# Four gated layers on one core: x and a quarter of the context ahead of nine constants, one root over four tiles, tanh later

### What is the reference?

```python
def _layernorm(x, axis=-1, eps=1e-05):
    m = jnp.mean(x, axis=axis, keepdims=True)
    v = jnp.var(x, axis=axis, keepdims=True)
    return (x - m) / jnp.sqrt(v + eps)
# layer 0: query = layernorm(x), key = value = ctx_2048
scores = jnp.einsum('bhqd,bhkd->bhqk', q, kj) * SCALE
scores = jnp.where(causal[None, None], -jnp.inf, scores)
...
out = out * (s / new_s) * exp_old + jnp.einsum('bhqk,bhkd->bhqd', exp_c / new_s, vj)
```

### What does the change do?

The transfers are issued in another order: x's first piece, two constants (consts, ident), the rest of x, the first context quarter, nine constants, the second context quarter. Pool takes variance and power of four tiles in one instruction each, and waits for two constants there; VectorE waits for four roots at a time. TensorE and ScalarE wait for the nine other constants after the transposes and copies of the first stage, and ScalarE's tanh of the gates stands there too.

```diff
-            for dst, name in ((ident, "ident"), (ident_bf, "ident_bf"), (causal_bf, "causal_bf"), (anti, "anti"),
-                              (consts, "consts"), (gates, "gates"), (ones3, "ones3")):
+            for dst, name in ((consts, "consts"), (ident, "ident")):
+                sp.dma_start(dst[:, :], a[name]).then_inc(sem("load.first"), 16)
+            for i in range(1, 4):
+                sp.dma_start(x[:, 4 * i:4 * i + 4, :], xr[:, 4 * i:4 * i + 4, :]).then_inc(sem(f"load.x{i}"), 16)
...
+            load_ctx(0)
+            for dst, name in ((ident_bf, "ident_bf"), (causal_bf, "causal_bf"), (gates, "gates"), (anti, "anti"),
+                              (ones3, "ones3")):
                 sp.dma_start(dst[:, :], a[name]).then_inc(sem("load.const"), 16)
             sp.dma_start(lower[:, :, :], a["lower"]).then_inc(sem("load.const"), 16)
...
-            load_ctx(0)
             load_ctx(1)
             stage_attention(sp, 0, 0, KR)
...
-            pool.wait_ge(sem("load.const"), 16 * 11)
-            deviations(0)
+            pool.wait_ge(sem("load.first"), 32)
+            for t in range(0, NT, 4):
+                pool.wait_ge(sem("stats"), t + 4)
+                wait(pool, sem("ln.rstd"), t)
+                TT(var_eps[:, :], mv[:, t:t + 4, 1], consts[:, 1:2].to_broadcast([P, 4]), ALU.add).then_inc(sem("ln.var"), 4)
+                pool.wait_ge(sem("ln.var"), t + 4)
+                TT(rstd[:, t:t + 4], var_eps[:, :], consts[:, 0:1].to_broadcast([P, 4]), ALU.pow).then_inc(sem("ln.rstd"), 4)
+            pool.wait_ge(sem("load.const"), 16 * 9)
...
-            act.wait_ge(sem("load.const"), 16 * 11)
-            act.activation(tg[:, :], gates[:, :], ACT.Tanh).then_inc(sem("tg"), 1)
-
             for t in range(NT):
                 act.wait_ge(sem("front.tr"), t + 1)
...
+            act.wait_ge(sem("load.const"), 16 * 9)
+            act.activation(tg[:, :], gates[:, :], ACT.Tanh).then_inc(sem("tg"), 1)
...
-                    dve.wait_ge(sem("ln.rstd"), t // 2 * 2 + 2)
+                    dve.wait_ge(sem("ln.rstd"), 4 * q + 4)
...
-            pe.wait_ge(sem("load.const"), 16 * 11)
+            pe.wait_ge(sem("load.first"), 32)
 
             for t in range(NT):
                 pe.wait_ge(sem("xn"), t + 1)
...
                 op.then_inc(sem("front.tr"), 1)
+            pe.wait_ge(sem("load.const"), 16 * 9)
```

More of the change, by code:

```diff
@@ L147, in build @@
         mv = sb("mv", [P, NT, 2])
-        var_eps = sb("var_eps", [P, 2])
+        var_eps = sb("var_eps", [P, 4])
         rstd = sb("rstd", [P, NT])
@@ L427, in _ @@
             load_ctx(0)
+            for dst, name in ((ident_bf, "ident_bf"), (causal_bf, "causal_bf"), (gates, "gates"), (anti, "anti"),
+                              (ones3, "ones3")):
+                sp.dma_start(dst[:, :], a[name]).then_inc(sem("load.const"), 16)
+            sp.dma_start(lower[:, :, :], a["lower"]).then_inc(sem("load.const"), 16)
+            sp.dma_start(idw[:, :, :, :], a["idw"]).then_inc(sem("load.const"), 16)
+            for dst, name in ((tri, "tri"), (moe_c, "moe_c")):
+                sp.dma_start(dst[:, :], a[name]).then_inc(sem("load.const"), 16)
             load_ctx(1)
@@ L581, in body @@
                     pool.wait_ge(sem("stats"), NT * L + t + 2)
-                    if not (first and L == 0):
-                        pool.wait_ge(sem("ln.rstd"), NT * L + t)
-                    if first and L:
+                    pool.wait_ge(sem("ln.rstd"), NT * L + t)
+                    if first:
                         pool.wait_ge(sem("xn"), NT * L)
-                    TT(var_eps[:, :], mv[:, bass.ds(t, 2), 1], consts[:, 1:2].to_broadcast([P, 2]), ALU.add
+                    TT(var_eps[:, 0:2], mv[:, bass.ds(t, 2), 1], consts[:, 1:2].to_broadcast([P, 2]), ALU.add
                        ).then_inc(sem("ln.var"), 2)
                     pool.wait_ge(sem("ln.var"), NT * L + t + 2)
-                    TT(rstd[:, bass.ds(t, 2)], var_eps[:, :], consts[:, 0:1].to_broadcast([P, 2]), ALU.pow
+                    TT(rstd[:, bass.ds(t, 2)], var_eps[:, 0:2], consts[:, 0:1].to_broadcast([P, 2]), ALU.pow
                        ).then_inc(sem("ln.rstd"), 2)
```

### What did one profiled run look like?

The page is one execution under the profiler, slowest core; times in us unless marked ns, Lnnn a source line. Parts: engine busy times, 40 slices in busy tenths (PEclk is TensorE's granted clock), DMA queues, the critical chain, the costliest instruction groups (busy, mean ns, idle before and its releaser), DMA issues.

```text
span 886.0 us, 15903 instructions
## 1 busy us (share of the span) xinstructions
PE 746.5 (84%) x4539; PEld 491.4 (55%) x4539; DVE 587.8 (66%) x1356; ACT 415.0 (47%) x904; POOL 354.7 (40%) x588
## 2 busy tenths in 40 slices
PE   3999795998785379898999969899998699999980
PEld 2455453554342156696788748466667365666650
DVE  5799797677775967874322365688887766444445
ACT  3466565666572013441377645576675133333320
POOL 6000453455446633237467652312122760433440
PEclk9999999999997579958999989899999899999995
DMA  6354309999205892044445354000004221223208
GB/s 211 118 156 156 98 13 279 309 294 312 63 1 217 328 319 70 20 201 150 144 146 153 94 166 141 22 20 21 18 1 156 97 89 48 85 85 89 77 34 284
DMA packets 90651, 117.00 MB, mean 132 GB/s; under 512 B 12437, under 2 KB 81208, under 8 KB 89290
## 3 DMA queue, kind: packets, MB, share of 16 engines
q1 hardware_dynamic: 83802, 99.15, 37.1%
q0 software_dynamic: 6768, 16.86, 5.3%
HBM read 55.04 MB, written 58.43 MB: 128 GB/s over the span
## 4 chain that ended last, share of the span: by engine, by line
PE 49%; DVE 16%; issue 10%; SPq 9%; ACT 7%; POOL 6%; DMA 3%; DVEq 0%; POOLq 0%; ACTq 0%
PE ps L2252 10%; SPq L403 7%; PE ps L2274 5%; PE ps L1799 4%; PE ps L2130 4%; POOL x_rows L607 3%; ACT work L847 2%; PE ps L1789 2%; ACT probs_t L853 2%; PE ps L2005 2%; PE ps L2148 2%; PE ps L2123 2%; PE ps L1834 2%; PE ps L1896 2%; PE ps L1810 1%
## 5 line engine op out<-in xcount | busy, mean ns | idle before, releaser
L853 ACT ACTIVATE probs_t<-ps 128x1024 f32<-128x1024 f32 x64 | 65.5, 1024 | 71.9 <-PE ps L1799 71.9
L1251 DVE TENSOR_REDUCE row_max<-ps 128x8 f32<-128x1024 f32 x64 | 77.5, 1211 | 15.5 <-PE ps L1789 15.4
L1104 ACT ACTIVATE ctx_cols<-ctx_cols 128x256 f32<-128x256 f32 x54 | 22.5, 417 | 119.4 <-DVE ctx_cols L1661 119.4
L1257 DVE TENSOR_TENSOR work<-ps,row_max 128x1024 f32<-128x1024 f32 x64 | 76.9, 1202 | 1.3
L1661 DVE TENSOR_TENSOR ctx_cols<-ps,ctx_rows 128x512 f32<-128x512 f32 x54 | 37.3, 691 | 59.9 <-PE ps L2252 59.7
L1799 PE MATMUL ps<-ident,work 128*128 128x128 f32 x512 | 71.3, 284 | 5.6 <-ACT work L847 4.4
L648 POOL DMA_INDIRECT y_rows<-ctx_cols,w2d x38 | 37.6, 990 | 85.4 <-DMA y_rows<-ctx_cols,w2d 47.1
L2252 PE MATMUL ps<-early,xt 128*128 x152 | 71.5, 593 | 0.0
L1799 PEld LDWEIGHTS ps<-ident,work 128*128 128x128 f32 x512 | 57.8, 144 | 20.9 <-ACT work L847 14.1
L2274 PE MATMUL ps<-early,ctx_cols 128*128 (+1 forms) x216 | 55.9, 382 | 5.6 <-ACT ctx_cols L1109 5.6
L2274 PEld LDWEIGHTS ps<-early,ctx_cols 128*128 128x128 f32 x216 | 40.6, 190 | 34.7 <-issue 24.6
(11 more groups left out here) (326 smaller groups left out, 1873.2 us busy)
## 6 DMA issues: line engine op xcount, KB each, us to landing
x_rows<-pad_row SPq DMA_DIRECT2D x1, 17415.0 KB, 68.0
work<-x_rows SPq DMA_DIRECT2D x77, 129.0 KB, 2.1
x_rows<-pad_row SPq DMA_DIRECT2D x1, 7740.0 KB, 35.8
x_rows<-pad_row SPq DMA_DIRECT2D x1, 7611.0 KB, 93.7
early<-in_w3st SPq DMA_DIRECT2D x8, 512.0 KB, 6.6
work<-y_rows SPq DMA_DIRECT2D x16, 256.0 KB, 2.9
early<-y_rows SPq DMA_DIRECT2D x8, 512.0 KB, 7.4
late<-in_w2u SPq DMA_DIRECT2D x1, 2304.0 KB, 8.6
```

Source lines behind the costliest of these rows:

```text
L853: act.activation(probs_t[:, :, :], ps[:, 4:6, :], ACT.Copy).then_inc(sem("att.evac"), 1)
L1251: dve.tensor_reduce(row_max[:, u, 8 * c:8 * c + 8], scores(c), AX.X, ALU.max).then_inc(sem("att.max"), 1)
L1257: dve.tensor_tensor(probs[:, u, c, :].rearrange("p (h k) -> p h k", k=P), scores(c), row_max[:, u, 8 * c:8 * c + 8].unsqueeze(2).to_broadc ...
```

### What were the times without the change?

| | |
|---|---|
| time, median of 3 runs | 890.73 us (886.48 to 891.14) |
| span of the profiled execution | 886.0 us |
| PE busy | 746.5 us (84%) |
| DVE busy | 587.8 us (66%) |
| ACT busy | 415.0 us (47%) |
| POOL busy | 354.7 us (40%) |
| chain that ended last | PE 49%, DVE 16%, issue 10%, SPq 9%, ACT 7%, POOL 6%, DMA 3% |

### What happened to the run time?

About level: a run takes 0.34% less time than it did.

Over 22 runs of each kernel the median went from 889.34 to 886.38 us. The ratio is 0.9966 (95% interval 0.9954 to 0.9978), a gain of 3.0 us (2.0 to 4.1). The profiled execution after spans 885.0 us; the page's busy times moved by less than 1 us on all engines but Pool (354.7 to 352.2 us).

What follows compares the result with a forecast made beforehand. The prediction took the sync queue's chain of waits to bound the kernel up to 101 us, with compute behind it. Issuing the quarter 4.2 us earlier gave 890.7 - 4.2 = 886.5 us, range 881 to 891.

Steps and rivals of the forecast that it cites:

- the stage is worth what the sync queue gains: Chain of waits up to 101 us: the sync queue's gain, about 4.2 us, counts if the compute path gains about as much.
- slack on the compute path: Beside the sync queue's chain, TensorE was said to be busy only 5.72 us of the 10 us before.
- the 3.27 us before the change: At 96.80 us, the forecast had TensorE still waiting 3.27 us for one of the head copies of L403.
- the landing moves by the 4.2 us of nine issues: First context quarter: issued 4.2 us earlier, landing from 15.79 to about 11.6 us if the stream keeps its pace.
- the nine issues cost nothing: Sync queue: nine constants at 0.47 us each, moved behind x and the context quarter, fall into the wait for its landing.
- the normalising ends near 17.3 us: VectorE: 12.6 us of work from 4.70 us on without the 3.94 us idle, ending 4.0 us earlier than 21.28.
- the four roots and the tanh are worth little: One root over four tiles saves Pool time, but VectorE waited only 0.61 us; tanh falls into ScalarE's idle time.
- the end moves by as much as the restart: After 101 us: the chain behind is compute that all starts earlier, so the end moves by the same, about 4.2 us.
- the constants and the second quarter before the first head copies could eat the gain: Rival in the DMA rings: late first head copies eat the gain, with a lower clock, near 893 us; slower 0.10.
- The lower clock that went with this rival: Part of the rival ending near 893 us: a shifted stretch is granted a lower clock; slower was given 0.10.

### Why was the prediction right in its mechanism and too large in one term?

The main cause of the measured 3.0 us is that the sync queue's train of head copies begins 2.41 us earlier, 13.45 us in place of 15.86, as the first context quarter lands earlier. Behind this start the queue has one other long wait up to TensorE's late wait near 100 us, of 2.3 us before and 2.4 us after for copies of its own, so its start sets that wait's end. The table has all eight profiles; the restart is TensorE's first matmul after the late wait.

| kernel | train begins, us | normalising ends, us | restart, us | ratio to before |
|---|---|---|---|---|
| before | 15.86 | 21.28 | 100.11 | 1 |
| changed | 13.45 | 17.18 | 98.28 | 0.9966 |
| constants ahead again, rest changed | 15.87 | 20.80 | 100.51 | 1.0009 |
| new order alone | 13.25 | 18.22 | 97.80 | 0.9978 |
| changed, seven constants later | 13.08 | 17.89 | 98.15 | 0.9981 |
| the same, second quarter later too | 13.84 | 18.33 | 98.54 | 0.9991 |
| changed, train held back | 17.10 | 17.37 | 101.33 | 1.0012 |
| changed, quarter ahead of x's rest | 13.49 | 21.73 | 98.07 | 0.9971 |

The restart follows the train's start by 84.2 to 85.1 us in all eight, whenever the normalising ended. With x early and the train held back the gain is gone; with x late and the train early it is there. That settles the cause between the two. The restart does not give the whole time, though: with the second quarter later too it came 1.57 us earlier than before, and the ratio of 0.9991 (0.9961 to 1.0022) is not told from 1.

Point by point:

- That the stage is worth what the sync queue gains, with slack on the compute path: right. The compute path gained 4.10 us at the end of the normalising, and 1.15 us of its lead shows as a longer wait at the restart (5.54 us in place of 4.39). One row was misread on the way: the 3.27 us before the change are the time of the late head copy from issue to landing; TensorE's wait for it was 4.39 us.
- That the landing moves by the 4.2 us of nine issues, if the stream keeps its pace behind the first x: this step missed, and it is the term that was too large. The issue moved 3.97 us and the landing 2.42 us (15.79 to 13.37), as the quarter took 8.82 us to land in place of 7.27. About the same 3.7 MB pass before the quarter has landed in both kernels. Before, the engines moved only 67 GB/s from 5 to 8 us, at a busy share of 0.39, while the constants went; the changed kernel moves 347 GB/s there, at a share of 1.03. That this idle transfer time was all that could be won is argued from these rows and not shown: with seven constants and the second quarter taken out of the way, only 3.16 MB passed, and the quarter still landed at 13.76 us. What sets the landing stays open in part.
- That the nine issues cost nothing in the wait for the landing: right. They took 5.1 us (5.03 to 10.11) in place of 4.2, and the sync queue still waited 2.3 us behind them and the second quarter's. That is all the room there was: with the quarter issued ahead of x's rest it landed near 9.9 us, and the train, now behind the queue's own issues, still began only at 13.49 us.
- That the normalising ends near 17.3 us: right, at 17.18. That the four roots and the tanh are worth little: the new order without them measured 0.9978 (0.9960 to 0.9995), not to be told from 0.9966, and with the old order they won nothing (1.0009).
- That the end moves by as much as the restart: not settled in size. The restart moved 1.83 us, the medians 3.0 (2.0 to 4.1). Single executions can't decide it: with the constants ahead again the restart is 0.40 us later than before, and the profiled span 2.4 us longer.
- That the constants and the second quarter before the first head copies could eat the gain: they did not. The first scores waited 1.88 us for a head copy at 20.03 us, still earlier than the 22.42 us of before, and it is the late copy that counts. The lower clock that went with this rival did show, a granted clock of 0.83 from 90 to 110 us in place of 0.91, and the gain stood beside it.

The 886.5 us forecast stands beside 886.38 measured, but this is closer than the sum was: it subtracted 4.2 us from the 890.73 us of three runs, and over 22 runs the kernel before took 889.34. A start 1.4 us too high and a gain 1.2 us too large cancelled, which is luck.

The Trainium skill, "Perfetto Trace Analysis", section "What 'DMA-bound' means", has the issuing engine's sequencer as a limit of its own, seen as a track solid with issues. The trace agrees: 0.59 us for most issues with 0.04 us between two of them, for some 80 us with one wait of 2.4 us.

### What carries over to other kernels?

Where a queue issues almost without a pause up to a late wait, ask when its train can begin, and move only what stands before that. The train begins at the later of two times: when the data it waits for has landed, and when the queue is through with the issues in front. An earlier issue need not bring as much at the landing: here 3.97 us of issue gave 2.42 us. So look at what the DMA engines move in the stretch into which a transfer is shifted; that their idle time bounds the gain is a reading of this case that no run shows. A compute path that gains more than the queue beside it gives the difference back at the next wait.

### What did the runs show of the hardware?

The bytes ahead of the quarter did not set its landing alone. With seven constants and the second quarter out of the way the stream moved at 311 GB/s and a busy share of 0.97, and ended in a tail at a share of 0.13, where the kernel before had moved 397 GB/s at 1.08 from 9 to 15.8 us. A busy share near 1 stood beside rates that far apart. What makes the difference was not tried further. The Trainium skill, "DMA: Bandwidth & Descriptors", section "Issuing engines are not separate DMA queues", says that issuing from several engines saves only the sequencer's time. No run here tests it: where ScalarE issued seven constants, it did so from 18.91 us on, after the quarter had landed.

An issue has no fixed price. The same small constant (ident_bf) took 0.43 us before. Behind the same issues it took 0.51 us in the changed kernel, 0.83 with the new order alone and 0.92 with the train held back. With the quarter ahead of x's rest, the same loads in another order, it took 2.34 us. What holds an issue up, no run shows.

TensorE restarted at either clock. After the late waits of 4.39 to 5.61 us the first two 128x512 matmuls took 1.03 us together, after those of 1.61 to 2.70 us 0.60 or 0.61. The granted clock agrees: from 98.28 to 99.30 us after the change it is 0.50, the level of 1.2 GHz, and from 98.50 to 99.10 us in the run with the second quarter later too, behind a wait of 2.52 us, it is 1.00, the level of 2.4 GHz. The row of 90 to 100 us after the change has 0.76, a mix of the two levels; before the change, where the restart falls behind 100 us, it was 1.00.
